# Loading ahead of three layer boundaries, and four pieces of context work moved from the first layer's end into the second layer's first batch

## The diff under test

Several buffers of SBUF are now shared by the layers, so that the next layer's first inputs can be loaded in the closing step of a layer: the latent layer's first x, wk, wq and parameters; the second recurrent layer's first x, parameters and first weights; the cross layer's batches 0 to 2. The first layer's own are issued in the start block, x ahead of the constants and the weights behind them. In a recurrent layer the full guest weights and the two contexts for step 7 are loaded during step 6, each once its buffer is free. The cross layer has a buffer for each of the 8 batches and asks for all in order at its start. Batch 7's four guest pieces of the first layer go to the latent layer's first batch, one in each of head pairs 3 to 6, between scores and transpose.

```diff
-PE_END = ([C_OT, D_FV, GUEST, C_WO, GUEST, GUEST, E_XT, GUEST, GUEST, E_FK, E_FR, E_FV, GUEST, GUEST, GUEST],
+PE_END = ([C_OT, D_FV, GUEST, C_WO, GUEST, E_XT, GUEST, GUEST, E_FK, E_FR, E_FV],
           [C_OT, D_FV, GUEST, C_WO, GUEST, E_XT, GUEST, GUEST, E_FK, E_FR, E_FV])
-ACT_END = ([V_SQUARE, C_OT, GUEST, GUEST, V_NORM2, GUEST, E_XT, GUEST, GUEST, E_FK, E_FR, GUEST, GUEST, GUEST],
+ACT_END = ([V_SQUARE, C_OT, GUEST, GUEST, V_NORM2, E_XT, GUEST, GUEST, E_FK, E_FR],
...
+GUEST_SLOTS = ({1: (2, 4, 6, 8, 12, 13), 2: (2, 8, 10, 13), 6: (2, 8, 10, 14), 7: (1, 3, 5, 7, 9, 11, 13, 14), B: range(4), B + 1: range(4)},
...
+CONTEXT_IN = ({4: "xin0", 5: "xin1", 7: "late0"}, {0: "e0", 1: "e1", 2: "e0", 6: "xin0", 7: "xin1"})
...
+LATE_AT = ((3, 0), (4, 0), (5, 0), (6, 0))
...
+    sp.dma_start(as_tokens(k["xin0"]), x_src.rearrange("b (s p) e -> b p s e", p=P)[0]).then_inc(s["x_loaded"], 16)
+    sp.dma_start(front_views(k)[3], w["par"]).then_inc(s["weights"], 16)
+
+
+def load_first_weights(sp, k, s, w):
+
+    w1, td1, w2, _ = front_views(k)
+    sp.dma_start(w1[:, :, :], w["w1"].rearrange("(c p) n -> p c n", p=P)).then_inc(s["weights"], 16)
+    for i, dst in enumerate(v_rows_views(k)):
+        sp.dma_start(dst, w["WvT"].rearrange("(o p) n -> p o n", p=P)[:, 2 * i:2 * i + 2, :]).then_inc(s["weights_v"], 16)
+    sp.dma_start(w2[:, :, :], w["w2"]).then_inc(s["weights_a"], 16)
+    sp.dma_start(as_weights(k["wk"]), w["Wk"].rearrange("(c p) n -> p c n", p=P)).then_inc(s["weights_a"], 16)
+    sp.dma_start(td1[:, :, :], w["td1"].rearrange("(c p) n -> p c n", p=P)).then_inc(s["weights_a"], 16)
+
+
+def load_latent_first(sp, k, s, w, x_src):
+
+
+    sp.wait_ge(s["x_stored"], 16)
+    sp.dma_start(as_tokens(k["sx"]), x_src.rearrange("b (s p) e -> b p s e", p=P)[0]).then_inc(s["l_x"], 16)
+    sp.dma_start(as_weights(k["pairs"][0]), w["wk"].rearrange("(c p) n -> p c n", p=P)).then_inc(s["l_weights"], 16)
+    sp.dma_start(k["l_par"][:, :], w["par"]).then_inc(s["l_weights"], 16)
+    sp.dma_start(as_weights(k["pairs"][1]), w["wq"].rearrange("(c p) n -> p c n", p=P)).then_inc(s["l_weights_q"], 16)
...
+def cross_first(k):
+
+    parts = [k["sx"][:, :]] + ring_parts(k)
+    return [[as_tokens(parts[3 * i]), as_state(parts[3 * i + 1]), as_tokens(parts[3 * i + 2])] for i in range(3)]
+
+
+def load_cross(sp, s, n, buffers, x_src, keys, values):
+
+    xtok, kT, v = buffers
+    sp.wait_ge(s["x_stored"], 16 * B + 16 * (n + 1))
+    sp.dma_start(xtok, x_src.rearrange("b (s p) e -> b p s e", p=P)[n]).then_inc(s[f"x_in{n}"], 16)
+    wait_pieces(sp, s, 1, n)
+    sp.dma_start(kT, keys[n]).then_inc(s[f"x_in{n}"], 16)
+    sp.dma_start(v, values[n]).then_inc(s[f"x_in{n}"], 16)
+
+
...
+                def load_last_guests(st, g):
+
+                    n = st.n(-1)
+                    if g == 1:
+                        wait_apart(sp, s, s["k"], up_to(n, 1, 1))
+                        sp.dma_start(wk[:, :, :], guest["keys_w"]).then_inc(s["guest_w"], 16)
+                        wait_apart(sp, s, s["tanh_d"], up_to(st.n(0), 4, 4))
+                        load_context("xin0", [p.batch for p in pieces_here if p.home == "xin0"][0])
+                    elif g == 7:
+                        wait_apart(sp, s, s["v"], up_to(n, 1, 1))
+                        sp.dma_start(wv[:, :, :], guest["values_w"]).then_inc(s["guest_w"], 16)
+                    elif g == 10:
+                        wait_apart(sp, s, s["tanh_d"], up_to(n, 4, 4))
+                        load_context("xin1", [p.batch for p in pieces_here if p.home == "xin1"][0])
...
@@ -507,14 +590,6 @@
                         for i in range(2):
                             last = max(p.out for p in pieces_here if p.t < 2 and p.product < 0 and p.out % 2 == i)
                             wait_apart(sp, s, s[f"guest_out{i}"], 16 * (last // 2 + 1))
-                    if st.first_t == B - 1:
-                        n = st.n(0)
-                        wait_apart(sp, s, s["k"], up_to(n, 1, 1))
-                        wait_apart(sp, s, s["v"], up_to(n, 1, 1))
-                        wait_apart(sp, s, s["tanh_d"], up_to(n, 4, 4))
-                        load_guest_weights(wk, wv)
-                        for home in ("xin0", "xin1"):
-                            load_context(home, [p.batch for p in pieces_here if p.home == home][0])
...
+                        if st.first_t == B - 2:
+                            load_last_guests(st, g)
...
@@ -539,6 +616,10 @@
                         if st.wkv:
                             for p in st.pieces(g + 1):
                                 store_piece(st, p)
+                    if st.first_t == B:
+                        wait_apart(sp, s, s["shift_mixed"], up_to(st.n(1), 5, 5))
+                        wait_apart(sp, s, s["reduced"], up_to(st.n(1), NG, NG))
+                        load_next(sp)
...
+        wk, wq, wv = as_weights(k["pairs"][0]), as_weights(k["pairs"][1]), as_weights(k["wk"])
...
-                sp.wait_ge(s["x_stored"], 16)
-                sp.dma_start(xtok[0][:, :, :], xs[0]).then_inc(s["l_x"], 16)
-                load(wk, "wk", "l_weights")
-                sp.dma_start(par[:, :], w["par"]).then_inc(s["l_weights"], 16)
-                load(wq, "wq", "l_weights_q")
                 wait_pieces(sp, s, 0, 0)
                 load_keys(0)
                 sp.dma_start(maski, mask[0].partition_broadcast(P)).then_inc(s["l_mask"], 16)
                 load(wv, "wv", "l_weights_v")
                 load_values(0)
+                sp.dma_start(late_in, w["ctxT"][late[0].batch]).then_inc(s[context_sem(late[0].home)], 16)
...
+                    if st.last:
+                        wait_apart(sp, s, s["l_nt_made"], up_to(n - 1, 1, 1))
+                        wait_apart(sp, s, s["l_stored"], 16)
+                        load_next(sp)
...
                         wait_apart(sp, s, s["l_new"], up_to(n - 1, 2, 2))
                         sp.dma_start(xd[n - 1], xnew[:, :, :]).then_inc(s["l_stored"], 16)
                     if st.this and st.more:
 
-                        wait_apart(sp, s, s["l_masked"], up_to(n, 2 * NH, 2 * NH))
-                        wait_apart(sp, s, s["l_mask"], up_to(n, 16, 16))
-                        sp.dma_start(maski, mask[n + 1].partition_broadcast(P)).then_inc(s["l_mask"], 16)
+                        if not st.first:
+                            wait_apart(sp, s, s["l_masked"], up_to(n, 2 * NH, 2 * NH))
+                            wait_apart(sp, s, s["l_mask"], up_to(n, 16, 16))
+                            sp.dma_start(maski, mask[n + 1].partition_broadcast(P)).then_inc(s["l_mask"], 16)
                         if st.first:
-                            wait_pieces(sp, s, 0)
+                            for i, p in enumerate(late):
+                                sp.wait_ge(s["guest_read"], p.made + 1)
+                                if p.kind == 0:
+                                    sp.dma_start(keys_dram[p.batch][:, 2 * p.q:2 * p.q + 2, :], late_out[i])\
+                                        .then_inc(s[f"guest_out{p.out % 2}"], 16)
+                                else:
+                                    sp.dma_start(values_dram[p.batch][:, p.q, :], late_out[i])\
+                                        .then_inc(s[f"guest_out{p.out % 2}"], 16)
+                            wait_apart(sp, s, s["l_masked"], up_to(n, 2 * NH, 2 * NH))
+                            wait_apart(sp, s, s["l_mask"], up_to(n, 16, 16))
+                            sp.dma_start(maski, mask[n + 1].partition_broadcast(P)).then_inc(s["l_mask"], 16)
+                            for batch in range(1, B - 1):
+                                wait_pieces(sp, s, 0, batch)
+                        elif isinstance(n, int) and n + 1 == B - 1:
+                            wait_pieces(sp, s, 0, B - 1)
                         load_keys(n + 1)
                         wait_apart(sp, s, s["l_values"], up_to(n, NC, NC))
                         load_values(n + 1)
...
+                def late_piece(p):
+
+                    if p == late[0]:
+                        pe.wait_ge(s["l_bias_row"], 3)
+                        pe.wait_ge(s[context_sem(p.home)], 16 * p.load)
+                    else:
+                        pe.wait_ge(s["guest_read"], p.made)
+                    if p.kind == 0:
+                        for o in range(2):
+                            m = product_cm(mlp_bank[:, o * T:o * T + T], wk, late_in, 2 * p.q + o)
+                    else:
+                        m = product_tm(mlp_bank, wv, late_in, p.q)
+                    m.then_inc(s["guest_made"], 1)
+
                 def filler(st, p, half):
 
                     if st.lag:
                         mlp(st, p, half)
                     elif st.first and (p, half) == (2, 0):
                         value_bias_through_wo()
+                    elif st.first and (p, half) in LATE_AT:
+                        late_piece(late[LATE_AT.index((p, half))])
...
```

(113 more changed lines are left out.)

33 lines of the change are left out of this document (12 added, 21 removed).

## The computation

```python
x = recurrent(x, ctx, W0)
x = latent(ctx, x, mask, W1)     # softmax over [ctx keys | x keys], 16 heads, then RMSNorm and a 512-2048-512 MLP
x = recurrent(x, ctx, W2)
q, k, v = x @ w_q.T, ctx @ w_k.T, ctx @ w_v.T
x = x + alpha * (softmax(q @ k.T / sqrt(512)) @ v) @ w_o.T
```

## Baseline

| what | us |
|---|---|
| measured, median of 3 (range) | 2956.77 (2955.93 to 2960.7) |
| the profiled execution, its span | 2950.46, 2948.6 |
| TensorE matmul busy | 2660.3 (90%) |
| VectorE, GpSimd, ScalarE busy | 1635.5, 1120.4, 989.1 |
| all engines of the start block met at | 7.2 |
| last VectorE instruction of E_FV, first recurrent layer, ends | 917.5 |
| first instruction of the latent layer's block | 926.8 |
| head pairs of the latent layer's first batch, a later batch's | 8.6 to 9.6 each, 9.9 to 11.8 each |
| GpSimd's clearing of buffers at the start of the second recurrent layer | 1956.1 to 1959.9 |
| last VectorE instruction of E_FV, second recurrent layer, ends; first DMA issue of the cross layer | 2848.8; 2849.7 |

### One profiled run, no edit

How to read it: one execution, slowest core, us unless ns; L and a number is a source line. 1 busy time by engine, 2 the same in 40 slices (tenths; PEclk the granted TensorE clock), 3 DMA queues, 4 the chain that set the end, 5 groups by cost and what they waited for, 6 DMA issues and landing times. The chain is left out here.

```text
span 2948.6 us, 38134 instructions
## 1 busy us (share of the span) xinstructions
PE 2660.3 (90%) x13672; PEld 1729.5 (59%) x13672; DVE 1635.5 (55%) x2390; ACT 989.1 (34%) x1823; POOL 1120.4 (38%) x879
## 2 busy tenths in 40 slices
PE   6979999999698699999999999877989989996887
PEld 4556666666355475666656666545656656664454
DVE  2768887877641433434434334214787878877512
ACT  3224333341222433525435344212323333332222
POOL 2866776677320000000000000005876757766200
PEclk9999999999899799999999999989999999998999
DMA  5556544545425100010000000043555545445124
GB/s 178 178 155 164 138 122 125 140 128 127 120 64 184 67 15 24 8 32 17 15 26 6 31 17 8 8 177 99 146 140 133 139 130 130 122 127 157 58 93 164
DMA packets 136971, 288.33 MB, mean 98 GB/s; under 512 B 11056, under 2 KB 54192, under 8 KB 135760
## 3 DMA queue, kind: packets, MB, share of 16 engines
q1 hardware_dynamic: 136784, 285.84, 33.5%
HBM read 241.79 MB, written 44.02 MB: 97 GB/s over the span
## 5 line engine op out<-in xcount | busy, mean ns | idle before, releaser
L1159 DVE TENSOR_TENSOR_SCAN r_ring<-V,r_ring 128x512 f32<-128x512 f32 x512 | 593.7, 1205 | 167.3 <-ACT V L917 159.5
L991 POOL TENSOR_TENSOR r_ring<-r_ring,r_kT 128x1020 f32<-128x1020 f32 x256 | 604.2, 2360 | 0.0
L1005 POOL TENSOR_TENSOR r_ring<-r_ring,r_rT 128x1024 f32<-128x1024 f32 x96 | 226.5, 2359 | 171.8 <-DVE r_ring L1159 171.8
L1637 POOL TENSOR_TENSOR l_xnew<-l_xtok,l_b 128x512 f32<-128x512 f32 x16 | 19.9, 1267 | 707.2 <-DMA x_after<-l_xnew 663.1
L980 POOL TENSOR_TENSOR r_m<-r_m,r_ext 128x1024 f32<-128x1024 f32 x80 | 173.9, 2175 | 203.4 <-DVE r_m L1139 203.4
L1346 PE MATMUL D<-l_xnT,l_w 128*128 128x256 f32 x1024 | 239.1, 388 | 13.2 <-DVE l_hidden L1693 7.2
L1424 PE MATMUL D<-l_w,l_hidden 128*128 128x512 f32 x512 | 232.1, 598 | 0.8 <-DVE l_hidden L1693 0.8
L1346 PEld LDWEIGHTS D<-l_xnT,l_w 128*128 128x128 f32 x1024 | 192.0, 192 | 65.3 <-issue 25.3
L1562 ACT ACTIVATE l_probs<-l_probs,l_small 128x512 f32<-128x512 f32 x256 | 182.4, 713 | 120.9 <-DVE l_small L1670 118.7
L754 PE MATMUL O<-r_ring,red 128*32 128x256 f32 x2048 | 163.2, 395 | 61.1 <-POOL r_ring L1005 24.6
L1164 DVE TENSOR_TENSOR r_ring<-r_ring,O 128x1024 f32<-128x1024 f32 x160 | 195.3, 1221 | 5.5
(11 more groups left out here) (218 smaller groups left out, 4701.6 us busy)
## 6 DMA issues: line engine op xcount, KB each, us to landing
r_ring<-v_rows SPq DMA_DIRECT2D x256, 512.0 KB
x_after<-r_xr SPq DMA_DIRECT2D x16, 512.0 KB, 6.9
l_w<-in_l_w SPq DMA_DIRECT2D x2, 4096.0 KB, 25.9
v_rows<-r_vb SPq DMA_DIRECT2D x256, 31.9 KB
r_xin<-in_x SPq DMA_DIRECT2D x8, 512.0 KB, 8.8
r_gc<-in_ctxT SPq DMA_DIRECT2D x8, 512.0 KB, 8.9
r_xr<-in_x SPq DMA_DIRECT2D x8, 512.0 KB, 8.0
l_xtok<-x_after SPq DMA_DIRECT2D x8, 512.0 KB, 3.8
```

The costliest lines, as they stand in the source:

```text
L991: pool.tensor_tensor(kv[:, :, 1:T], kv[:, :, 1:T], kT[parity][:, c:c + 1, 0:T - 1].broadcast_to([P, 4, T - 1]), ALU.mult).then_inc(s["kv"], 1)
L1005: pool.tensor_tensor(ring[g % RING][:, :, :], ring[g % RING][:, :, :], rT[st.parity][:, g // 4:g // 4 + 1, :].broadcast_to([P, 4, T]), ALU ...
L1159: dve.tensor_tensor_scan(half, wrep[:, :], half, 0.0, ALU.mult, ALU.add)\
```

## A guess before measuring

TensorE, busy 90% of the span, was taken as the bound, standing still for loads with the other engines behind it. Terms 17 + 11 + 14 - 8 + 2 + 5 + 11 = 52 us, from 2956.8 to 2905, range 2892 to 2921.

## Measured

Change in run time: -2.4%.

The changed kernel takes 2884.64 us (median of 3 runs, 2884.32 to 2887.59) against 2956.77: 72 us less, a ratio of 0.9756 with a 95% interval of 0.9733 to 0.9778. The profiled execution took 2884.32 us. For before it was 2950.46, 6 us under its own median, so the two traces differ by only 66.1 us; in them 14 of the 20 us can be looked for. The runs of before made beside the experiments spread from 2948.9 to 2965.7 us.

The account below looks back on a forecast made before the run.

Parts of the forecast that it names:

- Late pieces charged 8 us: Latent layer's first batch: 14.2 us of moved pieces stand on its loop; masking overlaps about 2 us of each; 8 us charged.
- Step 7 priced at 28 us: Step 7 of both recurrent layers: issuing the loads in step 6 takes off waits of 17 and 11 us, hardly covered.
- The cross layer priced at 16 us: Cross layer's waits for x: of 8.7 us at its start about 5 go, of 12.6 in five later waits about 11.
- The start of the kernel put at 0: Kernel's start: GpSimd's clearing, behind a longer start block, leaves a gain of 0 from the earlier loads.
- The latent layer's start: Latent layer begins about 1 us after the last VectorE instruction, at 918.4 instead of 931.2: 13 us gained.
- the second recurrent layer's (2.6, forecast 2): Second recurrent layer's start: the load wait of 5.2 us goes, but GpSimd's clearing hides all but 2 us.
- the queue's new waits in step 6: Slower case, chance 0.02: scans' ring loads queue behind waits for projections; with late pieces at the lower clock, 2970 us.
- The 1 us for the piece taken out before E_XT: First recurrent layer's end: removing this piece gains about 1 us; its place mostly turns into a wait for the normalization.

## Looking back

### Why the forecast was wrong

**The main cause.** The change is 72 us faster because it takes away places where TensorE, and every engine behind it, stood still for a load, and because TensorE comes out of fewer such waits at its lower clock. By undoing one part at a time: the loads of the guest weights and contexts during step 6 instead of in step 7 of both recurrent layers are worth 37.5 us (2922.1 with them put back; ratio to before 0.9897 instead of 0.9756); eight sets of buffers in the cross layer instead of three, 14.5 us (2899.15; 0.9812); the four pieces moved into the latent layer's first batch, 9.6 us (2894.26; 0.9808). The three sum to 61.6 of the 72 us. The rest is the first loads of a layer issued in the layer before, which was not timed alone. In the traces the gap before the latent layer's first transposes went from 13.7 to 0.9 us. From VectorE's first instruction on the last product to its first on the latent layer's queries it is 32.6 us before, 24.3 with only the loads moved ahead, 18.8 with the pieces moved too: 8.3 us for the loads, 5.5 for the pieces. The gap before the cross layer's first transposes went from 6.2 to 0.9, and the second recurrent layer starts 2.6 us sooner. Each was forecast, with its sign, but for one term. The sizes were off, nearly all to the same side. The two profiled runs differ by 66.1 us, 14 more than the 52 that were forecast, and these 14 can be placed.

**Late pieces charged 8 us: the step that failed most.** The forecast took the four pieces (14.2 us of matmuls) to lengthen the first latent batch, since they stand on the loop of scores, transposes and copies. They do: with three quarters of their matmuls left out the batch is 3.9 us shorter, so, by proportion, about 5 us in all. But the forecast left out that the pieces would change the clock. Without them TensorE idles 2.8 to 3.8 us in most head pairs and is granted 1.2 GHz in that idle time or right behind it: granted clock 0.79 over the head pairs, transposes of 1.94 us instead of 1.06. With them it is 0.94, and the batch takes 102.2 us instead of 105.0 (105.3 before the change). So the clock gave back about 8 us, an estimate from these figures (2.8 gained on the whole, and the 5 that the pieces cost). The move cost -3 us there instead of +8, 11 of the 14 us that the two traces leave to explain.

The Trainium skill, in "TensorE: Matmul & The Clock Gate", section "HAM oscillation — how this bites in real kernels", describes waits for loads that let TensorE fall back to its lower clock again and again. Here the traces agree: the 16.9 us wait for a load in step 7 is followed by matmuls of 6.45 us that take 3.62 without it, and the batch without the pieces has seven stretches at the lower level, with waits for VectorE's copies. They add that work put into such waits can pay for itself.

**Step 7 priced at 28 us, by the length of its two waits.** The waits were rightly read (16.9 and 11.7 us) and rightly held to be uncovered; the second, for which the trace shows no releaser, comes back with the loads, so it is theirs too. With the loads of both steps put back the kernel had 17.2 and 11.8 us of wait again and took 35.5 us more in the trace, 37.5 in the timed runs. Part of the difference was in view: 6.45 us for matmuls that take 3.62 at the full clock. The forecast named that loss, as 2 us where it is 2.8, and then did not add it. In the second layer the product right behind the wait, 3.7 us at the full clock, took 5.6 to 5.7. The rest is in later instructions and not attributed further; in the traces of before and after the gain is 20.8 and 12.8 us.

**The cross layer priced at 16 us; it gave 22.** Of 12.6 us of waits in five batches only 11 were counted, as if something behind them were hidden. Nothing was: from the first softmax to the last result before takes 15.0 us longer. With three sets of buffers put back alone it is 14.1 us for 11.8 us of wait: one product at the lower clock (5.30 against 3.68 us) and about 0.1 us per waiting batch besides. The start gave the 5.2 us of the load's landing as forecast, and 2.2 us more: before, the layer began at the lower clock (16 matmuls of scores 6.50 us, now 5.17, and the transposes 1.97, now 1.07). The 1.3 us of the scores are luck: in all six kernels made by undoing or cutting a part of the change VectorE starts the first softmax 12.2 us behind its first instruction on the last product of the layer before, in the changed kernel 10.9, before 18.4.

**The start of the kernel put at 0; it costs 1.5 to 3 us.** That GpSimd's clearing of buffers would hide the earlier x was right, and it was said that the start block gets longer. It lets the engines go at 10.4 us instead of 7.2, the clearing ends 3.1 us later, and the first transposes stand at 17.8 instead of 16.8. The first scan is 1.5 us later than before. With these loads put back alone it comes 2.6 us earlier than in the changed kernel, and the time is 2882.57 us, too near to tell.

**What was right.** The latent layer's start (13.9 us ahead, forecast 13), the second recurrent layer's (2.6, forecast 2), and that the queue's new waits in step 6 would not hold up the scans: VectorE is as far ahead or behind at the end of step 6 as at its beginning, within 0.5 us in both layers. The 1 us for the piece taken out before E_XT can't be seen: from late in step 7 to the last product the two traces differ by 0.1 us.

**What stays open.** The last 6 us of the 20 by which the forecast missed are the difference between the profiled run of before and its median; runs of the same kernel differ by up to 17 us, the longer ones at a lower mean clock (2965.7 us at 0.963, 2948.9 at 0.967). Set beside each other stretch by stretch, the two traces also differ where nothing was forecast. Between step 7 and the last product of the second recurrent layer the changed kernel loses 4.3 us (141.4 against 137.1). This is mostly its own trace: the six other kernels with the change or parts of it take 133.0 to 139.9 there. From the parameters of that layer to its step 7 it loses 2.4 us, and here the others side with it: all seven take 724.5 to 727.5 us, before 722.2. From the first scans to step 7 of the first recurrent layer it is likewise 658.2 to 661.2 against 657.0. So some 2 us in each layer may belong to the change; with one trace of before, and no run that tries them, the cause is open.

### What to carry to other kernels

Price a wait at its length and what runs behind it at the lower clock, not at its length less a discount: here 29 us of wait cost 35, and 11.8 cost 14. A stretch in which TensorE idles a few microseconds over and over can take work from elsewhere at less than nothing, even on its critical loop; read the granted clock of that stretch before charging for it. Where one semaphore gathers several loads, see that the first user needs them all: with few buffers that alone doubled the wait.

### What the runs showed of the hardware

- In the latent layer's first batch without the late pieces TensorE's granted clock fell to 1.2 GHz seven times; it idled 2.8 to 3.8 us ahead of the second transposes of a pair, which came 7.6 to 10.9 us apart, as they did before the change (single pairs spread more than the 8.6 to 9.6 us of the table of before). With the pieces these waits were 1.4 us, and the clock stayed at 2.4 GHz from the first late piece to the end of the batch but for one stretch of 3.4 us, which began 1 us behind an idle time of 3.5 us.
- From one layer's last VectorE instruction to the first TensorE instruction of the next, with its inputs in place, 0.9 us passed, at the latent layer and at the cross layer.
- One issue of a load held the queue for very different times. In the changed kernel the 1 MB of Wk took 0.43 us to issue and the 1 MB of Wr, with about 4 MB of other loads issued ahead of it, 5.3 us; the same issue of Wr took 2.7 us before, behind the same weights. In the first 80 us TensorE has no wait that ends with a load.
